# A graph network's one-hot compares read their row of numbers from PSUM in four of six passes

## The edit

A copy of the row of numbers is put at the start of PSUM bank 0 at the beginning of PL0, PL3a, PL3b and PL3c. There the compares, those of the row tiles among them, read it from PSUM; the offsets still come from SBUF and the one-hot matrix still goes to SBUF. PL1 and PL2 keep on reading the row in SBUF.

```diff
@@ -285,11 +285,13 @@
                 skip_runtime_bounds_check_because="dst holds node numbers below N, the padding N")
             return b
 
+        iota_ps = bank(0, P)
+
         def dve_s(dve, ps, i, column, js):
 
 
             for j in js:
-                dve.tensor_scalar(out=S[:, j % U, :], in0=w("iota"), scalar1=column[:, bass.ds(i * U + j, 1)],
+                dve.tensor_scalar(out=S[:, j % U, :], in0=w("iota") if ps in (PL1, PL2) else iota_ps, scalar1=column[:, bass.ds(i * U + j, 1)],
                                   scalar2=None, op0=ALU.is_equal).then_inc(ps.s_ready, 1)
 
         def dve_add(dve, ps, b, i, js, first=0):
@@ -888,6 +890,7 @@
 
             def sum_pass(ps):
                 dve.sem_inc(ps.added, 4)
+                setup(dve.tensor_copy(iota_ps, w("iota")))
                 dve_s(dve, ps, 0, rel, range(HALF))
                 with dve.Fori(0, NIT) as i:
                     b = dve_bases(bass.ds(i * U, U))
@@ -909,7 +912,7 @@
 
                 def row_s(q, h):
                     dve.wait_ge(rows_summed[h], q + ps.turns + 1)
-                    dve.tensor_scalar(out=row_S[:, h, :], in0=w("iota"),
+                    dve.tensor_scalar(out=row_S[:, h, :], in0=iota_ps,
                                       scalar1=rel[:, bass.ds(q * 2 + ROW_AT + h, 1)],
                                       scalar2=None, op0=ALU.is_equal).then_inc(rows_ready[h], 1)
 
```

## The computation

```python
h = relu(layernorm(x))                                          # ahead of each layer
x = x + L0(h)   # segment_sum(h[src] + edges @ We + b, dst), then a two-layer MLP
x = x + L1(h)   # segment_sum(relu([h[dst], h[src], ea] @ W1 + b) @ W2 + b, dst), MLP, layernorm
x = x + L2(h)   # segment_max(theta(h)[src] + (phi - theta)(h)[dst], dst)
x = x + L3(h)   # three times: relu(h @ ws + segment_sum(h[src], dst) / deg @ wn + b)
```

## Baseline

| what | value |
|---|---|
| profiled execution, its own time | 13463.91 us |
| its span | 13462.1 us |
| GpSimd busy | 9490.0 us (70%), x9933 |
| TensorE matmul busy | 9326.4 us (69%) |
| VectorE busy | 6104.6 us (45%) |
| gathers of passes one to three (L252) | x4992, mean 949 ns |
| gathers of the last three passes (L231) | x4833, mean 959 ns |
| compares of `dve_s` with `rel` (L292) | x8177, mean 284 ns |
| adds of `dve_add` (L301) | x9825, mean 286 ns |

### Profiler output for the unedited kernel

One profiled execution on the slowest core, in us unless ns is written; L12 is line 12 of the kernel. 1 busy time (PEld: TensorE's weight loads), 2 busy tenths in 40 slices (PEclk: granted clock), 3 DMA queues, 4 the chain that ended last, 5 costly groups with the idle time before them and its releaser, 6 DMA issues. The chain is left out here.

```text
span 13462.1 us, 284832 instructions
## 1 busy us (share of the span) xinstructions
PE 9326.4 (69%) x42980; PEld 6098.0 (45%) x42981; DVE 6104.6 (45%) x22010; ACT 1501.4 (11%) x3204; POOL 9490.0 (70%) x9933
## 2 busy tenths in 40 slices
PE   6888888888888877777775555556666665555555
PEld 5666665566666554545452222224444444222222
DVE  4333333455555456666663333334444443333334
ACT  1000002344444310000010000001000001000000
POOL 5777774677777447777756777775777775777776
PEclk6555555677777655555555555555555556555555
DMA  4333331122222111111111111111222221111111
GB/s 99 86 85 85 86 86 46 43 52 52 52 52 51 33 28 40 39 40 39 39 34 28 29 29 29 29 29 54 56 56 56 56 56 41 29 29 29 29 29 34
DMA packets 667509, 637.35 MB, mean 47 GB/s; under 512 B 393521, under 2 KB 408881, under 8 KB 666050
## 3 DMA queue, kind: packets, MB, share of 16 engines
q0 software_dynamic: 314400, 375.36, 14.7%
q1 hardware_dynamic: 332394, 248.64, 6.6%
q10 hardware_dynamic: 19512, 3.36, 0.1%
HBM read 540.79 MB, written 80.67 MB: 46 GB/s over the span
## 5 line engine op out<-in xcount | busy, mean ns | idle before, releaser
L1160 PE MATMUL PS<-arena 128*64 128x128 f32 (+3 forms) x28282 | 6252.9, 387 | 3551.7 <-DMA arena<-table,idxw 1099.5
L1160 PEld LDWEIGHTS PS<-arena 128*64 128x64 f32 (+3 forms) x28282 | 3967.4, 202 | 5648.1 <-issue 2726.6
L252 POOL DMA_INDIRECT arena<-table,idxw x4992 | 4738.7, 949 | 1675.0 <-issue 1400.9
L231 POOL DMA_INDIRECT arena<-table,idxw x4833 | 4633.6, 959 | 1526.5 <-issue 1311.2
L301 DVE TENSOR_TENSOR agg<-PS,agg 64x128 f32 (+2 forms) x9825 | 2809.7, 286 | 5365.3 <-PE PS L1160 4928.7
L292 DVE TENSOR_SCALAR arena<-W,rel 128x128 f32<-128x128 f32 x8177 | 2197.1, 284 | 29.2 <-issue 19.2
L1160 PE MATMUL PS<-W,arena 17*128 17x64 f32 (+6 forms) x5092 | 1068.7, 394 | 90.1 <-ACT arena L633 39.8
L1160 PEld LDWEIGHTS PS<-W,arena 17*128 17x128 f32 (+3 forms) x5092 | 1015.2, 301 | 179.5 <-issue 119.6
L695 ACT ACTIVATE arena<-PS 128x320 bf16<-128x320 f32 x1672 | 731.5, 438 | 1280.6 <-PE PS L1256 1274.3
L1079 DVE TENSOR_TENSOR_SCAN arena<-arena,PS 64x512 f32<-64x512 bf16 x416 | 528.8, 1271 | 588.2 <-PE PS L1343 586.4
L633 ACT ACTIVATE arena<-agg 64x896 f32 (+5 forms) x70 | 65.9, 941 | 6164.8 <-PEq L361 4077.3
(11 more groups left out here) (101 smaller groups left out, 2334.9 us busy)
## 6 DMA issues: line engine op xcount, KB each, us to landing
arena<-table,idxw POOLq DMA_INDIRECT x9825
arena<-table ACTq DMA_DIRECT2D x6400, 0.2 KB
arena<-table SPq DMA_DIRECT2D x6400, 0.2 KB
arena<-ea_in SPq DMA_DIRECT2D x208, 256.0 KB, 3.0
edge_term<-arena SPq DMA_DIRECT2D x208, 256.0 KB
arena<-edge_term SPq DMA_DIRECT2D x208, 256.0 KB
arena<-table ACTq DMA_DIRECT2D x3200, 0.5 KB
arena<-table SPq DMA_DIRECT2D x3200, 0.5 KB
```

Of the source, the lines that this page charges most:

```text
L231: pool.indirect_dma_start(out=ps.msg[:, j, :], out_offset=None, in_=table[ps.k], in_offset=bass.IndirectOffsetOnAxis(ap=idxw[:, j:j + 1], ...
L252: pool.indirect_dma_start(out=ps.msg[:, j, :], out_offset=None, in_=table[ps.k], in_offset=bass.IndirectOffsetOnAxis(ap=idxw[:, j:j + 1], ...
L1160: return pe.matmul(out_, lhsT, rhs, start=start, stop=stop)
```

## A guess before measuring

GpSimd's back-to-back gathers were taken to set the pace where the change acts. Savings of 33 us, 36 us and a few us, less about 1 us for copies, made some 72 us off 13,481: 13,409 us, range 13,380 to 13,455.

## Measured

The edit hardly moved the run time (-0.45%).

The changed kernel takes 13428.67 us (median of 22 runs, 13364.42 to 13457.61), the kernel before in the same comparison 13483.97 us (22 runs, 13417.21 to 13499.87). The ratio is 0.9955, 95% interval 0.9939 to 0.9971: faster by 0.45%.

What follows compares the result with a forecast made beforehand.

Steps and rivals of the forecast that it cites:

- GpSimd sets the pace, a longer compare costs nothing: Where the change acts: gathers run back to back, 0.94 us plus 0.30 us gap; VectorE idles, so compare length alone costs nothing.
- The compare holds gathers that start inside it: Last three passes: an all-SBUF compare shuts GpSimd out early in a gather, 1.04 us against 0.94; PSUM row ends it.
- The sum: Savings of 33 us in PL3a, 36 us in PL3c, a few us elsewhere, less about 1 us for copies: some 72 us.
- The compare stays near 0.28 to 0.35 us: Compares reading the row in PSUM: 0.28 to 0.35 us each against 0.27 before, far inside VectorE's slack.
- The rival, that the exclusion hangs on the output in SBUF: PL3a and PL3c: exclusion stays, 0.02 us longer per gather, costing 64 us, 13,545 us; chance 0.03 for slower by over 0.3%.
- its phase is better: PL3b: GpSimd and VectorE happen to run in better phase, so a gather takes 0.944 us against 0.964 and 0.966.

## Review

### Why the prediction was right

The prediction said 13,409 us, 13,380 to 13,455, most likely faster by over 0.3%; 13,428.67 was measured, 0.45% faster (0.29% to 0.61%). The main cause is that gathers no longer wait for a running compare: such waits made up 71.8 of the 73.4 us by which the two slow passes, the first and the third of the last three, got shorter.

**GpSimd sets the pace, a longer compare costs nothing.** Right. The prediction held that GpSimd's gathers follow each other without a pause that VectorE could shorten. A compare grew from 284 to 337 ns, VectorE's busy time by 354 us, and the changed passes only got shorter. Between two gathers lies the same gap of about 0.30 us as before.

**The compare holds gathers that start inside it.** Right, and the main cause of the gain. The prediction read this from a single pair of gathers; the traces bear it out. With the row in SBUF, gathers that started with 200 to 250 ns of a compare to go took 1,040 ns in the mean, in place of 944; with the row in PSUM such gathers take 943. What the 2,100 gathers that started inside a compare took too much adds up to 71.8 us of these 73.4. With the row in PSUM in these two passes alone both took 2,011 us; with it in PSUM in the two other changed passes alone they stayed at 2,046 and 2,045. With every compare made twice in SBUF they grew to 2,060 and 2,066, with every compare made twice from PSUM they took 2,015; some 4 us of each of these are a shift of all gathers in both kernels whose cause is open.

The Trainium skill, "SBUF — State Buffer", section "Who interferes with whom", says that a `tensor_scalar` can enter a mode in which it takes a pair of ports that GpSimd needs too, and that a VectorE instruction with at most one SBUF input outside such modes does not contend with GpSimd. By the Trainium skill, "VectorE: DVE Perf Modes", section "What auto-detection actually checks", the mode wants a single source and the destination in SBUF. The traces agree: the compare with both in SBUF held gathers by up to 132 ns (the longest took 1,076 ns), the add with one operand in PSUM held none (944 ns in the mean), and a compare that still read its row in SBUF, but had a second source in PSUM, held none either (three passes of 2,011.3 us).

**The sum.** 33 us for the first of the three last passes and 36 us for the third were forecast, with a few us elsewhere; the trace shows 35.1 and 38.3, 4.2 in the first pass of all and 0.4 in the second of the last three. Against a forecast of 72 us that is 78 us.

**The compare stays near 0.28 to 0.35 us.** Right: 333 ns in the first and third of the last three passes, 342 in the second.

**The rival, that the exclusion hangs on the output in SBUF.** It fell: the one-hot matrix still goes to SBUF and 2,236 gathers of the two slow passes start inside a compare without being held.

**What the sum left out.** The medians moved by 55 us, not by 78, and the two profiled spans by only 6. The untouched second pass of the program took 2,121 us in the trace of before and 2,207 in that of after, with a mean granted TensorE clock of 0.75 and 0.70 in its middle. In the five further traces that length goes with the same clock, whatever was changed (below). The two kernels with that pass at 0.75 were the two in which no compare reads PSUM; but 10 of the changed kernel's 22 runs had a mean clock of 0.558 to 0.560 over the whole program, as high as that of the trace of before (0.558), so the change does not by itself bring the low clock. On one chip, runs at like clock of the half with the two slow passes changed and of the half without them stood 64 to 82 us apart, about the 67 us by which their four passes differ.

For the comparison of before with after, the missing 23 us stay open. They are not a matter of how many of the times were long ones. The 22 times of each kernel lie in two groups, before 7 at 13,417 to 13,433 us and 15 at 13,465 to 13,500, after 10 at 13,364 to 13,380 and 12 at 13,427 to 13,458, and from group to group the medians are 54 us apart both times. The clocks of the single runs of before are not known, so whether the second pass takes back a part within each group can't be told; nor was it tried what sets its clock. The forecast's 72 us is thus borne out pass by pass, while of the program's median only 55 us came; the forecast was 20 us too low, and its range, 75 us wide, held that.

The second of the last three passes lost nothing before the change, at 2,012 us: only 98 of its 1,611 gathers started inside a compare, and 902 inside an add. So the forecast was right that its phase is better. Its multiplications are 128 columns wide in place of 64 and take longer, 0.77 us in place of 0.66, so that add and compare come later after a gather. That this is what shifts the phase was not tried.

### What to carry to other kernels

Where GpSimd issues gathers back to back and sets the pace, sort its gathers by which VectorE instruction was running when they started: a mean that differs between passes with the same gathers (0.944 and 0.966 us here) is the sign. Move one operand of the offending instruction to PSUM, or write it in a form with a second source there; the instruction itself became some 60 ns longer, and that was free because VectorE had time to spare. Where one stage's length swings from run to run, judge a change by the stages it touches, or by runs at the same granted clock.

### What the runs showed that had not been expected

- Not every compare that overlaps a gather's start holds it. With up to 100 ns of the compare to go, nothing happens (943 ns). Of the 967 gathers that met more than 150 and up to 250 ns, 953 ended 0.815 to 0.824 us after the compare did, however much it had left: they wait for its end in full. An unheld gather has 0.82 of its 0.94 us left some 0.12 us after its start, so that is about where it needs what the compare holds. With more than 250 ns to go, that is when the compare began only some 17 ns ahead of the gather, hardly anything happens (947 ns).
- Gathers hold compares too, but only for a part of their length. Of 1,652 compares in the first of the last three passes before, 39 took over 300 ns, at a median of 269 and a maximum of 469; 35 of the 39 had started 0.50 to 0.70 us after a gather's start, where only 48 of the 1,652 start. In the second of these passes 132 of the 135 that started there took over 300 ns. After the change no compare of the three passes took over 352 ns, at medians of 333 and 342. The Trainium skill, "SBUF — State Buffer", section "SBUF: two separate sides", says that whichever of the two starts first gets the pair for its whole instruction and the other waits in full. These gathers do not show that: compares that began in the first 0.45 us of a gather in the first of the three passes took 290 ns at most, so a gather of 0.94 us does not keep VectorE out for its whole length.
- The length of the second pass, PL1, goes with the granted TensorE clock in the stretch from 2,500 to 4,500 us, over all seven traces: 0.75 with 2,121 and 2,122 us, 0.72 with 2,165 and 2,167, 0.71 with 2,176 and 2,186, 0.70 with 2,207. That swing of 86 us from one execution to the next is larger than the change.
- In PL1, gathers that start inside VectorE's addition of two SBUF operands (line 1023 before) are stretched too: 95 of them took 971 ns in the mean, the longest 1,195. The change does not touch that addition, and the same group took 1,038 ns (80 gathers) in the trace of after.
